# Self-attention with tiled scores and values, and probabilities normalised ahead of their transpose

### What is the reference?

```python
def sdpa(q, k, v, causal):
    scale = 1.0 / np.sqrt(q.shape[-1])
    scores = jnp.einsum('bhqd,bhkd->bhqk', q * scale, k)
    if causal:
        mask = jnp.tril(jnp.ones((q.shape[-2], k.shape[-2]), dtype=bool))
        scores = jnp.where(mask, scores, jnp.finfo(jnp.float32).min)
    p = jax.nn.softmax(scores.astype(jnp.float32), axis=-1).astype(q.dtype)
    return jnp.einsum('bhqk,bhkd->bhqd', p, v)
...
x = rms_norm(hidden_states, ln_in_w)
mixed = jnp.where(vm, x @ v_qkv, x @ l_qkv)
q, k, v = jnp.split(mixed, 3, axis=-1)
...
q, k = apply_rotary(q, k, position_ids, l)
ctx = sdpa(q, k, v, causal=True)
```

### What was edited?

Scores are computed from the 32 partitions of one head alone, without masked copies of q; the scale of 1/sqrt(32) goes into the split of the q weights in the projection stage. A step is now eight heads (half a batch) in two PSUM banks, alternating between two row tiles. ScalarE writes the exponents, VectorE inverts the sums, GpSimd multiplies the probabilities by them, and only then are they transposed, through one pair of PSUM banks. The values are the stationary operand, with 32 columns, and the product comes out with the head's features on the partitions, so that no transpose back follows. All loops are written out. In the diff the removed body of the function is left out; it stands above.

```diff
-                    self_attention(nc, sem, sbuf, d, q_rows, kv, bank, con, ident)
+                    self_attention(nc, sem, sbuf, d, q_rows, kv, ps, con, ident)
...
+        def weight_scale(j):
+
+            return 1.0 / float(np.sqrt(HD)) if order[ring[j][1]] < KT else 1.0
...
-                    act.activation(whi[j % 4], raw[j % 2][:, :], ACT.Copy).then_inc(w_high, 1)
+                    act.activation(whi[j % 4], raw[j % 2][:, :], ACT.Copy, scale=weight_scale(j)).then_inc(w_high, 1)
...
-                    dve.tensor_tensor(wlo[j % 4], raw[j % 2][:, :], whi[j % 4].bitcast(F32), ALU.subtract).then_inc(w_low, 1)
+                    dve.scalar_tensor_tensor(out=wlo[j % 4], in0=raw[j % 2][:, :], scalar=weight_scale(j), in1=whi[j % 4].bitcast(F32),
+                                             op0=ALU.mult, op1=ALU.subtract).then_inc(w_low, 1)
...
-def self_attention(nc, sem, sbuf, d, q_rows, kv, bank, con, ident):
+def self_attention(nc, sem, sbuf, d, q_rows, kv, ps, con, ident):
     T = NH // 4
+    STEPS = 2 * B
     with ExitStack() as st:
...
+        def many(n, name, shape, dt=F32):
+            return [sbuf(st, f"{name}{i}", shape, dt) for i in range(n)]
         causal = sbuf(st, "causal", [S, 4 * S], BF16)
         ident_b = sbuf(st, "ident_b", [S, S], BF16)
...
+        probs = many(3, "probs", [S, 2 * T, S])
+        probs_t = many(2, "probs_t", [S, 2, 2, T * S])
+        v = many(2, "v", [S, H])
+        neg_max, den, rden = many(2, "neg_max", [S, 2 * T]), many(2, "den", [S, 2 * T]), many(2, "rden", [S, 2 * T])
+        causal_f = probs[2][:, 0:4, :]
+        xb, vb = ps[:, 6, :], ps[:, 7, :]
+        (c_loaded, c_ready, v_turned, v_ready, scored, maxed, exped, inverted, normed, turned, copied, weighted, stored) = (
+            sem(x) for x in ("c_loaded", "c_ready", "v_turned", "v_ready", "scored", "maxed", "exped", "inverted", "normed", "turned",
+                             "copied", "weighted", "stored"))
+        def scores(s):
+            return ps[0:S, 2 * (s % 2):2 * (s % 2) + 2, 0:T * S]
         with nc.Block() as block:
             @block.sync
             def _(sp):
...
+                sp.dma_start(causal_f.rearrange("p j k -> p (j k)"), d["causal"]).then_inc(c_loaded, 16)
             @block.tensor
             def _(pe):
                 def turn_v(b):
...
+                    if b:
+                        pe.wait_ge(v_ready, b)
                     for t in range(T):
...
+                        ins = pe.transpose(vb[0:S, t * P:t * P + P], kv[:, T + t, b, :], ident)
                     ins.then_inc(v_turned, 1)
...
+                def score(s):
+                    b, p = s // 2, s % 2
+                    if s >= 2:
+                        pe.wait_ge(exped, s - 1)
+                    for i in range(2):
+                        pe.matmul(scores(s)[:, i], ident_b[:, :], causal[:, :], start=True, stop=False, skip_group_check=True)
+                    for t in range(T):
+                        for i in range(2):
+                            r = slice((2 * p + i) * HD, (2 * p + i + 1) * HD)
+                            ins = pe.matmul(scores(s)[:, i, t * S:t * S + S], q_rows[r, t, b, :], kv[r, t, b, :], start=False, stop=t == T - 1,
+                                            skip_group_check=True)
                     ins.then_inc(scored, 1)
...
+                def turn(s):
+                    pe.wait_ge(normed, s + 1)
+                    if s:
+                        pe.wait_ge(copied, s)
+                    for i in range(2):
+                        for t in range(T):
+                            ins = pe.transpose(ps[0:S, 4 + i, t * S:t * S + S], probs[s % 3][:, T * i + t, :], ident[0:S, 0:S])
                     ins.then_inc(turned, 1)
...
+                def weigh(b):
+                    pe.wait_ge(copied, 2 * b + 2)
+                    pe.wait_ge(v_ready, b + 1)
+                    if b:
+                        pe.wait_ge(stored, b)
+                    for t in range(T):
+                        for j in range(4):
+                            h = 4 * t + j
+                            ins = pe.matmul(xb[j * HD:j * HD + HD, t * S:t * S + S], v[b % 2][:, h * HD:h * HD + HD],
+                                            probs_t[b % 2][:, j // 2, j % 2, t * S:t * S + S], start=True, stop=True, skip_group_check=True)
                     ins.then_inc(weighted, 1)
...
                 pe.wait_ge(c_ready, 2)
...
+                for s in range(STEPS + 4):
+                    if 0 <= s - 3 < STEPS:
+                        turn(s - 3)
+                    if s >= 5 and s % 2:
+                        weigh((s - 5) // 2)
+                    if s < STEPS:
+                        score(s)
+                        if s % 2 == 0:
+                            turn_v(s // 2)
             @block.scalar
             def _(act):
...
+                def exponents(s):
+                    act.wait_ge(maxed, s + 1)
+                    if s >= 2:
+                        act.wait_ge(inverted, s - 1)
+                    if s >= 3:
+                        act.wait_ge(turned, s - 2)
+                    for i in range(2):
                         for t in range(T):
...
+                            n = T * i + t
+                            ins = act.activation(probs[s % 3][:, n, :], scores(s)[:, i, t * S:t * S + S], ACT.Exp, bias=neg_max[s % 2][:, n:n + 1],
+                                                 accum_out=den[s % 2][:, n:n + 1])
+                    ins.then_inc(exped, 1)
+                def keep_v(b):
+                    act.wait_ge(v_turned, b + 1)
+                    if b >= 2:
+                        act.wait_ge(weighted, b - 1)
+                    act.activation(v[b % 2][:, :], vb[0:S, 0:H], ACT.Copy).then_inc(v_ready, 1)
+                for s in range(STEPS):
+                    exponents(s)
+                    if s % 2:
+                        keep_v(s // 2)
+            @block.gpsimd
+            def _(pool):
+                for s in range(STEPS):
+                    pool.wait_ge(inverted, s + 1)
+                    pool.tensor_tensor(probs[s % 3][:, :, :], probs[s % 3][:, :, :], rden[s % 2][:, :].unsqueeze(2).to_broadcast([S, 2 * T, S]),
+                                       ALU.mult).then_inc(normed, 1)
             @block.vector
             def _(dve):
...
+                def row_max(s):
+                    dve.wait_ge(scored, s + 1)
+                    if s >= 2:
+                        dve.wait_ge(exped, s - 1)
+                    dve.tensor_reduce(neg_max[s % 2][:, :].rearrange("p (i t) -> p i t", i=2), scores(s).rearrange("p i (t k) -> p i t k", t=T),
+                                      AX_X, ALU.max, negate=True).then_inc(maxed, 1)
+                def invert(s):
+                    dve.wait_ge(exped, s + 1)
+                    if s >= 2:
+                        dve.wait_ge(normed, s - 1)
+                    dve.reciprocal(rden[s % 2][:, :], den[s % 2][:, :]).then_inc(inverted, 1)
+                def copy_turned(s):
+                    b = s // 2
+                    dve.wait_ge(turned, s + 1)
+                    if b >= 2:
+                        dve.wait_ge(weighted, b - 1)
+                    dve.tensor_copy(probs_t[b % 2][:, s % 2], ps[0:S, 4:6, 0:T * S]).then_inc(copied, 1)
                 def store(b):
...
+                    dve.wait_ge(weighted, b + 1)
+                    dve.tensor_copy(q_rows[:, :, b, :], xb[:, 0:T * S].rearrange("p (t s) -> p t s", t=T)).then_inc(stored, 1)
                 dve.wait_ge(c_loaded, 16)
...
+                dve.tensor_copy(causal[:, :], causal_f.rearrange("p j k -> p (j k)")).then_inc(c_ready, 1)
                 dve.tensor_copy(ident_b[:, :], ident[0:S, 0:S]).then_inc(c_ready, 1)
...
+                for s in range(STEPS + 4):
+                    if 0 <= s - 2 < STEPS:
+                        invert(s - 2)
+                    if s < STEPS:
+                        row_max(s)
+                    if 0 <= s - 3 < STEPS:
+                        copy_turned(s - 3)
+                    if s >= 5 and s % 2:
+                        store((s - 5) // 2)
```

More of the change, by code:

```diff
@@ L508, in _ @@
                 rotate(1, NT - 1)
-def self_attention(nc, sem, sbuf, d, q_rows, kv, bank, con, ident):
+def self_attention(nc, sem, sbuf, d, q_rows, kv, ps, con, ident):
     T = NH // 4
+    STEPS = 2 * B
     with ExitStack() as st:
-        def two(name, shape, dt=F32):
-            return [sbuf(st, f"{name}{i}", shape, dt) for i in range(2)]
-        causal_f = sbuf(st, "causal_f", [S, 4 * S])
+        def many(n, name, shape, dt=F32):
+            return [sbuf(st, f"{name}{i}", shape, dt) for i in range(n)]
         causal = sbuf(st, "causal", [S, 4 * S], BF16)
         ident_b = sbuf(st, "ident_b", [S, S], BF16)
[L525 to L539, removed]
+        probs = many(3, "probs", [S, 2 * T, S])
[9 more added lines that the diff above has]
+            return ps[0:S, 2 * (s % 2):2 * (s % 2) + 2, 0:T * S]
```

(71 more changed lines are left out.)

### Where does the old version spend its time?

One profiled execution on the slowest core, in us unless ns is written; L12 is line 12 of the kernel. 1 busy time (PEld: TensorE's weight loads), 2 busy tenths in 40 slices (PEclk: granted clock), 3 DMA queues, 4 the chain that ended last, 5 costly groups with the idle time before them and its releaser, 6 DMA issues. The chain is left out here.

```text
span 1503.1 us, 24550 instructions
## 1 busy us (share of the span) xinstructions
PE 1247.6 (83%) x8848; PEld 1157.4 (77%) x8848; DVE 878.3 (58%) x1279; ACT 639.9 (43%) x1403; POOL 410.9 (27%) x507
## 2 busy tenths in 40 slices
PE   4898979996757479999988568998999999665895
PEld 2888979996647368878776458997999999654895
DVE  7898646666664626666655576678533243254665
ACT  4332137774432335556544344443333232332762
POOL 0321234440000333333310244455223331231011
PEclk9899989997778659999998789999999999789898
DMA  4222200001000597876750213323322221343101
GB/s 162 71 85 71 72 6 0 0 0 43 28 1 0 140 199 193 191 210 172 198 151 11 73 43 113 123 87 101 99 72 84 64 78 43 100 128 105 55 23 66
DMA packets 68887, 129.95 MB, mean 86 GB/s; under 512 B 22840, under 2 KB 41372, under 8 KB 67244
## 3 DMA queue, kind: packets, MB, share of 16 engines
q1 hardware_dynamic: 66668, 122.50, 29.6%
q10 hardware_dynamic: 2112, 5.95, 1.3%
HBM read 100.80 MB, written 27.62 MB: 85 GB/s over the span
## 5 line engine op out<-in xcount | busy, mean ns | idle before, releaser
L1243 PE MATMUL ps<-x,whi 128*128 128x400 f32 x944 | 253.5, 348 | 18.1 <-DVE wlo L1475 9.8
L1243 PEld LDWEIGHTS ps<-x,whi 128*128 128x128 f32 x944 | 177.3, 191 | 19.9 <-DVE wlo L1475 10.4
L1038 DVE TENSOR_REDUCE neg_max<-ps 100x2 f32<-100x722 f32 x128 | 116.3, 908 | 130.2 <-PE ps L911 130.1
L1475 DVE TENSOR_TENSOR wlo<-raw,whi 128x1024 fp32r<-128x1024 f32 (+3 forms) x66 | 83.6, 1268 | 169.2 <-ACT whi L1331 169.2
L270 PE MATMUL ps<-big 128*128 128x400 f32 x720 | 149.4, 366 | 31.5 <-DVE big L432 23.6
L270 PEld LDWEIGHTS ps<-big 128*128 128x128 f32 x720 | 136.2, 199 | 37.1 <-issue 22.7
L1243 PE MATMUL ps<-x,wlo 128*128 128x400 f32 x472 | 163.7, 347 | 0.0
L1243 PE MATMUL ps<-big,whi 128*128 128x400 f32 x504 | 139.6, 353 | 20.6 <-POOL big L1427 17.2
L1331 ACT ACTIVATE whi<-raw 128x1024 fp32r<-128x1024 f32 (+3 forms) x82 | 74.3, 907 | 150.1 <-PE ps L1243 117.3
L1243 PEld LDWEIGHTS ps<-big,whi 128*128 128x128 f32 x504 | 95.0, 192 | 24.4 <-issue 17.6
L639 ACT ACTIVATE probs<-ps,neg_max 100x100 f32<-100x100 f32 x256 | 84.3, 345 | 23.5 <-DVE neg_max L652 22.5
(11 more groups left out here) (227 smaller groups left out, 2898.6 us busy)
## 6 DMA issues: line engine op xcount, KB each, us to landing
raw<-in_w_gu SPq DMA_DIRECT2D x44, 512.0 KB, 3.6
big<-cross_k SPq DMA_DIRECT2D x16, 1086.0 KB, 7.8
raw<-in_w_qkv SPq DMA_DIRECT2D x48, 256.0 KB, 2.6
cross_k<-k_hi SPq DMA_DIRECT2D x32, 362.0 KB, 6.3
raw<-in_w_down SPq DMA_DIRECT2D x16, 384.0 KB, 3.1
mem<-in_ctx_rows ACTq DMA_DIRECT2D x16, 363.0 KB
ctx_raw<-in_ctx_t SPq DMA_DIRECT2D x16, 362.0 KB, 4.6
cross_k<-k_lo SPq DMA_DIRECT2D x16, 362.0 KB, 6.1
```

Source lines behind the costliest of these rows:

```text
L1038: dve.tensor_reduce(neg_max[m % 2][:, 2 * pp:2 * pp + 2], sc[0:S, :, 0:M], AX_X, ALU.max, negate=True).then_inc(maxed, 1)
L1243: ins = pe.matmul(acc, w[j % 3][:, c:c + P], v[:, kt, cols], start=start and kt == kts[0] and n == 0, stop=stop and kt == kts[-1] and n == ...
L1475: dve.tensor_tensor(wlo[j % 3][:, 0:R], raw[j % 2][:, 0:R], whi[j % 3][:, 0:R].bitcast(F32), ALU.subtract).then_inc(w_low_v, 1)
```

### What were the times without the change?

| what | before |
|---|---|
| time, median of 3 runs | 1495.29 us (1495.19 to 1499.52) |
| the profiled execution's own time | 1504.85 us |
| its span | 1503.1 us |
| its mean granted TensorE clock | 0.911 |
| TensorE matmul busy (PE) | 1247.6 us, 83% |
| VectorE busy (DVE) | 878.3 us, 58% |
| ScalarE busy (ACT) | 639.9 us, 43% |
| GpSimd busy (POOL) | 410.9 us, 27% |

### Did it help?

Slower: a run takes 4.6% more time than it did.

| what | before | after |
|---|---|---|
| time, median of 4 runs | 1496.66 us (1495.19 to 1499.52) | 1563.96 us (1561.96 to 1574.0) |
| ratio to before, 95% interval | | 1.0464 (1.0422 to 1.0506) |
| span of the profiled execution | 1503.1 us | 1572.1 us |
| mean granted TensorE clock | 0.911 | 0.845 |
| PE busy | 1247.6 us | 1278.0 us |

The change makes the kernel slower, by 67 us by the medians and by 4.6% by the ratio, which is worked out from five runs of the kernel after (the fifth took 1568.6 us) and not from the two medians; a fourth run of the kernel before moved its median from 1495.29 to 1496.66 us. VectorE, ScalarE and GpSimd all have less to do, and TensorE has fewer matmuls (8784 records against 8848 in the whole kernel), yet TensorE is busy for longer.

The account below looks back on a forecast made before the run. TensorE and VectorE alternating in self-attention were to bound it: 32 steps of 4.6 to 5.3 us plus about 5 us fill and drain, 13 to 36 us more than before, and about 15 us for the clock: 1532 us, between 1506 and 1564.

Parts of the forecast that it names:

- Slower, because VectorE and TensorE take turns: Self-attention: maximum before copy and a single transposed buffer make the engines alternate once per eight heads; chance of slower 0.85.
- The sum of a step at full clock, 4.6 to 5.3 us: Self-attention, eight heads: maximum, copy, transposes, masks, scores, values and hand-overs in sequence; 32 times gives 147 to 170 us.
- The clock's cost of about 15 us: Self-attention: a clock loss like another stretch's 0.79, on 2.5 us of PE work per step, adds about 15 us.
- the full-clock part: Self-attention: 32 alternating steps plus about 5 us of pipeline fill and drain take 13 to 36 us more than before.
- The reason given for the clock, TensorE's idle time: Self-attention: PE would be busy about half of the time; where it was busy 26.62 of 40 us, the clock was 0.79.
- ScalarE, GpSimd and the weight splitting off the path: ScalarE's and GpSimd's gain in self-attention is off the path; the scaled weight splitting is hidden behind TensorE; no size given.

### Why was the prediction right on the direction and wrong on the size?

The main cause of the loss: TensorE did the change's work at half clock, in an order in which it and VectorE take turns. It was granted 0.50 from 220 to 420 us, nearly all of self-attention, where it had 1.00 before. Eight heads take 6.47 us instead of 4.35, times 32 about 68 us; the kernel went from 1496.66 to 1563.96 us (ratio 1.0464, 1.0422 to 1.0506). With the order of the change kept and 19 full-height float32 matmuls per batch added into TensorE's pauses, whose output nobody reads (the transposes of the values stand behind them, one step later), the clock was 1.00, eight heads took 4.60 us, and the kernel took 1500.75 us (ratio 1.0017, 0.998 to 1.0054). With the same matmuls at the same places reading 32 partitions instead of 128, TensorE was busy 40.00 of 40 us, the clock was 0.50, and the kernel took 1600.36 us. So it was the kind of work, and not whether TensorE was busy, that decided the clock between these two.

The clock does not cost this much in every order. The ratios to the kernel before:

| | clock at or near half | clock full |
|---|---|---|
| the order of the change, in turns | 1.0464 (clock 0.50) | 1.0017 (19 matmuls added per batch) |
| TensorE's scores put first, no turns | 1.0053 (clock 0.50 to 0.67) | 0.9906 (12 matmuls added per batch) |

In turns the half clock costs 4.5%; without them, 1.5%. The loss takes both.

Point by point:

- **Slower, because VectorE and TensorE take turns: right as a mechanism, and small at full clock.** The argument was that VectorE takes the maximum of a step before it copies the transposed probabilities of an earlier one, and that TensorE, with a single buffer for transposes, can't go on until that copy. The trace shows just this: TensorE stands waiting for that copy in every step from 260 to 380 us, 2.08 and 1.06 us in turn. But when the clock is full, the turns cost little against the kernel before: 4.60 us per eight heads against 4.35, 8 us over 32 steps, and no loss in the whole kernel that can be told from none.
- **The sum of a step at full clock, 4.6 to 5.3 us: right, at its lower end.** It was made from durations of the kernel before: 0.95 us for the maximum and for the copy, 0.7 for transposes, 0.7 to 1.4 for scores, 0.55 for values. With the clock full, the step was 4.60 us. (The added matmuls lengthened it little: the transposes started 0.25 us behind the end of VectorE's copy where they ended last, and 0.15 us with the change.) Scores came out at the cheap end, since two row tiles do run at a time: their records start 47 ns apart where full-height ones start 89 ns apart, (0.95 - 0.25) / 15 and (1.58 - 0.25) / 15, with 0.25 us off for the last record. The values were cheaper than taken: 32 records in 0.89 us per batch, not 1.1. The Trainium skill, "TensorEngine Tiling (Array Packing)", section "Performance Considerations", names four-fold tiling for a dimension of 32; the change uses two row tiles at a time, and the factor of 89 / 47 = 1.9 agrees with two.
- **The clock's cost of about 15 us: this is the step that failed.** The prediction took the mean clock of another stretch, 0.79, where TensorE was busy 26.62 of 40 us, because it expected TensorE busy for half of the time. The clock here was 0.50 from 220 to 420 us, and in this order that cost 1.0464 less 1.0017 of the kernel's time, 67 us. The term was too small by a factor of more than four. The work that it was put on was about right: 2.5 us per step, 80 us over 32 steps, take 80 us longer at 0.50. (At 0.79 they take about 21 us longer, so the 15 us were low by the prediction's own figures too.) The missed term moved the time from the forecast 1532 us to 1563.96 us, the very end of the range of 1506 to 1564 us; as a ratio, 1.0464, it lies past that end, which is 1.0459 times the 1495.29 us that the kernel before took in the runs known then. That the full-clock part was taken too large by some 10 to 30 us (13 to 36 us forecast, about 3 us by the ratio of 1.0017) hid part of the miss.
- **The reason given for the clock, TensorE's idle time: neither needed nor enough.** With the scores put ahead of the transposes, TensorE had no pause from 240 to 260 us (busy 20.00 of 20 us) and the clock was still 0.50. With the score matmuls alone made full-height (each head's scores are then the sum over four heads, which changes the result), TensorE was busy less than with the change (28.65 against 30.57 of 40 us) and waited as long in a step, and the clock rose to between 0.74 and 0.91; by the medians the kernel took 15 us less than with the change, 1548.78 us, although the score matmuls cost more. What TensorE was given to do decided, more than how much of the time it was busy. That pauses play no part is not shown: with the scores first the clock rose to 1.00 for a while in two places, and at both it was at half again a step after a pause, of 1.52 and of 1.67 us; a pause of 1.45 us between left it at 1.00.
- **The turns are what the low clock makes dear.** With VectorE's copy put ahead of its maximum the kernel took 1518.72 us (ratio 1.0135), with TensorE's scores put first 1508.66 us (ratio 1.0053): at half clock and without pauses TensorE's own work fills the step, 5.02 us with the scores first, where the change takes 6.47. Neither run held the clock at 1.00, and neither was faster than the kernel before.
- **The gain is there when the clock holds and the turns are gone.** With the scores first and 12 full-height matmuls per batch added, at a clock of 1.00 from 240 to 300 us, eight heads took 3.97 us and the kernel 1486.89 us (ratio 0.9906, 0.987 to 0.9942), 0.9% faster than before the change. With a full clock and the turns kept, the ratio was 1.0017, so the clock alone does not bring the gain; the turns cost about 1.1% more, 17 us, between these two runs, which also differ in the number of added matmuls. In the faster run the transposes of the values stand one step later, which takes out the pauses that TensorE had with the scores first; whether this or the added matmuls held the clock there is open.
- **ScalarE, GpSimd and the weight splitting off the path: right.** GpSimd's multiplication, 1.52 us in a step of 6.47, is waited for by TensorE once in the 32 steps, for 1.5 us, and the projection stage ends when it did before.

What stays open: how the low clock divides among the 32-row scores, the 32-column values, the transposes and the masks. Making the scores full-height gave back part of it (0.74 to 0.91 instead of 0.50), and the value tiles were not undone alone. Nor was it tried what the clock does with the scores first and without TensorE's pauses, but with no matmul added.

### What carries over to other kernels?

When a change makes TensorE's matmuls smaller, don't take the clock from a stretch with a like busy share: price the step at both levels of the clock, 4.6 and 6.5 us here. A busy TensorE is no sign of a full clock; look at one instruction that both versions share, here the mask matmul with a median of 351 ns before and 541 ns after (from the view by tile of either kernel):

```profile
L568 PE MATMUL ps<-causal,ident_b x64: 334/351/541, 207.9 to 347.7; 100*100 100x400 bf16 x64
L559 PE MATMUL ps<-causal,ident_b x64: 537/541/573, 207.4 to 408.0; 100*100 100x400 bf16 x64
```

A cheap way to see what the clock costs is to add full-height matmuls that nobody reads: if the granted clock rises and the kernel gets faster by having more to do, the clock had a part in the loss. It need not be the only remedy: here taking out the turns at half clock gave back 4.1%, and bringing back the clock with the turns kept 4.5%.

### What did the runs show of the hardware?

- TensorE at 0.50 while busy without a pause: 40.00 of 40 us with 32-partition matmuls added in the gap, and 20.00 of 20 us with the scores first. In the kernel before, the busy share and the clock seemed to go together (38.48 of 40 us at 1.00, 26.62 at 0.79).
- Extra work made the kernel faster twice: by 4.5% (ratio 1.0464 to 1.0017) with 19 full-height matmuls per batch in the pauses, and by 1.5% (1.0053 to 0.9906) with 12 per batch where there were hardly any pauses, together with the later transposes of the values.
- The same mix of matmuls without any added ran at either level: with the scores first, scores of 1.66 us at 272.86, of 0.95 us at 277.39, and of 1.66 us again at 284.77, behind a pause of 1.52 us.
- Spacing of records, with the last record's own time taken off: at half clock the added 32-partition matmuls start 167 ns apart, (2.87 - 0.37) / 15, and the scores, two row tiles at a time, 85 ns, (1.66 - 0.38) / 15; at full clock the scores start 47 ns apart, (0.95 - 0.25) / 15, and full-height ones 89 ns, (1.58 - 0.25) / 15. Column tiles go down to 21 ns per record at full clock, (0.89 - 0.25) / 31, and 38 ns at half, (1.56 - 0.37) / 31.
